# Written-out step orders in place of a scheduler by rough durations, in a pipeline of graphs on one core

**Profile.** One profiled execution on the slowest core, in us unless ns is written; L12 is line 12 of the kernel. 1 busy time (PEld: TensorE's weight loads), 2 busy tenths in 40 slices (PEclk: granted clock), 3 DMA queues, 4 the chain that ended last, 5 costly groups with the idle time before them and its releaser, 6 DMA issues.

```text
span 2943.4 us, 44320 instructions
## 1 busy us (share of the span) xinstructions
PE 2104.0 (71%) x13857; PEld 1211.6 (41%) x13857; DVE 1789.5 (61%) x5240; ACT 1348.5 (46%) x2490; POOL 1123.5 (38%) x1207
## 2 busy tenths in 40 slices
PE   0012713757879886988698877978699879987796
PEld 0011511524446543654355434544465446434243
DVE  5236146676668756885588666966687356337503
ACT  1002512425555664555455545556456445633263
POOL 2747646663760377026712673237501100100000
PEclk9985855878899988999899988999899889988798
DMA  6645946753661366226732575246611221121000
GB/s 186 64 69 94 84 75 139 105 87 85 104 112 51 89 105 126 50 66 107 131 56 80 87 136 60 65 95 117 94 46 57 57 58 41 48 51 29 23 1 8
DMA packets 177888, 230.86 MB, mean 78 GB/s; under 512 B 27327, under 2 KB 123996, under 8 KB 177628
## 3 DMA queue, kind: packets, MB, share of 16 engines
q0 software_dynamic: 33536, 68.75, 23.4%
q1 hardware_dynamic: 144092, 159.02, 19.1%
HBM read 183.76 MB, written 43.52 MB: 77 GB/s over the span
## 4 chain that ended last, share of the span: by engine, by line
PE 32%; DVE 31%; issue 17%; DVEq 5%; ACT 4%; DMA 4%; POOL 4%; SPq 2%; POOLq 0%; ACTq 0%
DVE tmp L1339 10%; PE PA L1695 5%; PE PY L1709 5%; PE PA L1698 5%; PE PH L1646 3%; PE PA L1674 3%; POOL G L905 3%; PE PY L1663 2%; DVEq L973 2%; DVE score L1023 2%; DVE top L1027 2%; DMA HB<-xs_dram 2%; DVE G L1055 2%; DVE res_f L1240 2%; SPq L857 2%
## 5 line engine op out<-in xcount | busy, mean ns | idle before, releaser
L905 POOL DMA_INDIRECT G<-table,slot_idx x792 | 831.8, 1050 | 260.0 <-issue 256.9
L1339 DVE CUSTOM_DVE_ANT_0 tmp<-PA,mask 128x1024 bf16<-128x1024 f32 x512 | 626.6, 1224 | 121.7 <-issue 121.6
L1493 ACT ACTIVATE HB<-PA 128x1024 f32<-128x1024 f32 x512 | 499.5, 1021 | 374.9 <-PE PA L1698 373.8
L1695 PE MATMUL PA<-QS,KS 99*128 99x512 bf16 x1024 | 414.9, 405 | 97.9 <-DVE tmp L1157 38.7
L745 POOL TENSOR_TENSOR pool_pad<-pool_pad 1x1 f32<-1x1 f32 x143 | 27.3, 202 | 1045.6 <-DMA ys_dram<-HB 583.5
L1698 PE MATMUL PA<-identb,mask 128*128 128x128 bf16 x4096 | 418.4, 227 | 0.0
L1674 PE MATMUL PA<-KS,QS 96*128 96x512 bf16 x1024 | 334.7, 416 | 102.5 <-DVE MX L1339 79.7
L1698 PEld LDWEIGHTS PA<-identb,mask 128*128 128x128 bf16 x4096 | 334.3, 102 | 139.0 <-issue 26.7
L1709 PE MATMUL PY<-HB,VS 128*32 128x512 f32 x2048 | 288.3, 637 | 0.2 <-ACT HB L1493 0.2
L741 DVE MEMSET dve_pad<- 1x1 f32 x668 | 39.2, 59 | 367.5 <-DMA G<-table,slot_idx 227.3
L1646 PE MATMUL PH<-W_sb,XT 128*128 x368 | 215.5, 673 | 33.9 <-ACT HB L1475 18.2
(11 more groups left out here) (200 smaller groups left out, 3072.4 us busy)
## 6 DMA issues: line engine op xcount, KB each, us to landing
adjm<-in_adj SPq DMA_DIRECT2D x64, 512.0 KB
adj_sb<-in_adj SPq DMA_DIRECT2D x40, 512.0 KB
G<-table,slot_idx POOLq DMA_INDIRECT x792
parts<-in_adj SPq DMA_DIRECT2D x24, 512.0 KB, 6.5
HB<-xs_dram SPq DMA_DIRECT2D x48, 256.0 KB, 6.3
ys_dram<-HB SPq DMA_DIRECT2D x48, 256.0 KB, 2.3
parts_dram<-parts SPq DMA_DIRECT2D x16, 768.0 KB, 4.0
QS<-parts_dram SPq DMA_DIRECT2D x96, 128.0 KB, 5.7
```

The lines of the kernel that those rows point to most:

```text
L905: pool.indirect_dma_start(G[:, t % 2, s, :], None, table, bass.IndirectOffsetOnAxis(slot_idx[:, t, s:s + 1], axis=0), bounds_check=ROWS - ...
L1339: ins = dve.tensor_tensor_reduce(out=junk, in0=psum(ps, step)[:, :], in1=mask[:, t, :], scale=1.0, scalar=LOWEST, op0=ALU.add, op1=ALU.max ...
L1493: act.activation(HB[:, kc % 2, 2 * pr:2 * pr + 2, :], psum(ps, key)[:, :].rearrange("p (h q) -> p h q", h=2), ACT.Exp, scale=float(D) ** - ...
L1695: pe.matmul(o, KS[0:SROWS + PARTS, h, kc * P:(kc + 1) * P], QS[0:SROWS + PARTS, h, half[qh]], start=True, stop=False)
```

**Old kernel.**

| | before |
|---|---|
| time, median of 3 runs | 2926.72 us (2921.91 to 2933.09) |
| profiled execution: time, span | 2945.09 us, 2943.4 us |
| TensorE busy | 2104.0 us (71%) |
| VectorE busy | 1789.5 us (61%) |
| ScalarE busy | 1348.5 us (46%) |
| GpSimd busy | 1123.5 us (38%) |
| chain that ended last | PE 32%, DVE 31%, issue 17%, DVEq 5%, ACT 4%, DMA 4%, POOL 4% |

**Task.**

```python
def _L0_gnn_ref(A, X, W, b):          # S = 25 first neighbours, gathered, maximum
    scores = jnp.where(A != 0, -arange(N), -inf)
    vals, idx = jax.lax.top_k(scores, S)
    feats = jnp.where(valid[..., None], vmap(lambda x, i: x[i])(X, idx), -inf)
    agg = feats.max(axis=2)           # at least 0 where the degree is <= S
    return relu(concat([X, agg]) @ W + b)

def _L0_ffn_ref(x, ...):              # 8 experts 128-512-128, the best 2 of each row
    out = sum over e of w_dense[:, e] * (gelu(xf @ W1[e] + b1[e]) @ W2[e] + b2[e])

def _L1_gnn_ref(x, adjacency, ...):   # attention, 8 heads of 16, masked by adjacency
    w = softmax(where(adjacency > 0, q @ k.T / sqrt(16), -1e9)); return (w @ v) @ Wo + bo

def _L1_ffn_ref(x, ...):              # router 128-64-6, 6 experts of 3 matrices, all computed
    combined = sum over the best 2 of routing_weight * expert_out

x = x + _L0_gnn_ref(adj, _layernorm(x), ...)
x = x + _L0_ffn_ref(_layernorm(x), ...)
x = x + _L1_gnn_ref(_layernorm(x), adj, ...)
x = x + _L1_ffn_ref(_layernorm(x), ...)
```

**Modification.** The scheduler, its durations and its gates go. The order of steps of each kind of pass is written out as a list of names, nine lists for twelve passes, and most steps have other places in them than the scheduler gave. What a step does, its waits, its buffers and the number of banks stay. The diff is cut to the list of the whole pass, that of the last pass, the core of the scheduler and the callers.

```diff
-COURSE = {
...
+ORDERS = {
...
+    "whole": """
+        load_adj.0 load_mask.0 shift take gT gnn lnv.2 sq.2 ln.2 st.0.0.0 deg.0 class.0 load_res st.0.0.1 gnn_add
+        av.0.0.0 st.0.0.2 av.0.0.1 find.0 qT qk.0 sp.0 st.0.0.3 av.0.0.2 st.0.0.4 av.0.0.3 lnv.1 st.0.0.5 av.0.0.4
+        st.0.0.6 qk.1 sp.1 sq.1 av.0.0.5 load_adj.1 st.0.0.7 av.0.0.6 load_adj.2 st.0.1.0 av.0.0.7 st.0.1.1 ln.1 t0
+        deg.1 av.0.1.0 st.0.1.2 lg0 cha.0 ex.0 av.0.1.1 fina.0.0 class.1 find.1 load_adj.3 st.0.1.3 av.0.1.2 st.0.1.4
+        deg.2 av.0.1.3 st.0.1.5 av.0.1.4 finb.0.0 finc.0.0 class.2 rank dest st.0.1.6 find.2 deg.3 gather.0 pmax.0
+        av.0.1.5 st.0.1.7 class.3 av.0.1.6 st.1.0.0 av.0.1.7 st.1.0.1 av.1.0.0 st.1.0.2 fina.0.1 gather.1 av.1.0.1
+        st.1.0.3 find.3 load_adj.4 deg.4 load_adj.5 av.1.0.2 st.1.0.4 class.4 av.1.0.3 st.1.0.5 av.1.0.4 finb.0.1
+        find.4 finc.0.1 st.1.0.6 av.1.0.5 st.1.0.7 av.1.0.6 deg.5 chb.0 st.1.1.0 pmax.1 class.5 av.1.0.7 projt.0
+        mask.0 st.1.1.1 find.5 load_adj.6 deg.6 wt.0 wc.0 av.1.1.0 st.1.1.2 stack.0 class.6 load_mask.1 av.1.1.1
+        st.1.1.3 av.1.1.2 st.1.1.4 projm.0 av.1.1.3 find.6 st.1.1.5 av.1.1.4 st.1.1.6 fina.1.0 load_adj.7 gather.2
+        proja.0 pmax.2 finb.1.0 s.0.0 s.0.1 s.0.2 s.0.3 mask.1 load_mask.2 av.1.1.5 st.1.1.7 finc.1.0 s.1.0 s.1.1
+        deg.7 s.1.2 av.1.1.6 scatter class.7 s.1.3 mask.2 av.1.1.7 v fina.1.1 b.0 ba.0 finb.1.1 gather.3 finc.1.1
+        load_mask.3 s.2.0 s.2.1 projt.1 projm.1 proja.1 xs.0 lnv.3 s.2.2 xs.1 xT.0 up.0 up.1 ut.0 stack.1 xT.1 s.2.3
+        mask.3 load_mask.4 s.3.0 s.3.1 sq.3 up.2 ut.1 s.3.2 s.3.3 dn.0 up.3 gather.4 ut.2 dn.1 up.4 ln.3 s.0.4 s.0.5
+        t1 xs.2 pmax.3 pmax.4 ut.3 dn.2 r1 up.5 ut.4 s.0.6 s.0.7 dn.3 xT.2 up.6 lg1 sm s.1.4 s.1.5 ut.5 dn.4 up.7 ut.6
+        dn.5 find.7 smx u1.0 ye.0 s.1.6 up.8 ys.0 s.1.7 xs.3 u1.1 u2.0 ut.7 s.2.4 s.2.5 dn.6 up.9 ut.8 cha.1 dn.7 xs.4
+        s.2.6 s.2.7 xT.3 up.10 ut.9 dn.8 s.3.4 ex.1 up.11 ut.10 s.3.5 s.3.6 s.3.7 ye.1 dn.9 up.12 gather.5 mask.4
+        load_mask.5 s.4.0 ut.11 dn.10 up.13 ut.12 pmax.5 dn.11 xT.4 up.14 chb.1 s.4.1 s.4.2 u1.2 gather.6 ut.13 dn.12
+        s.4.3 up.15 wt.1 wc.1 s.4.4 s.4.5 b.1 ba.1 y1.0 s.4.6 s.4.7 mask.5 again ye.2 ys.1 ys.2 ut.14 load_mask.6
+        dn.13 up.16 ut.15 dn.14 up.17 ut.16 dn.15 pmax.6 ye.3 s.5.0 s.5.1 acc1.0 u2.1 u1.3 y1.1 acc1.1 u2.2 gather.7
+        pmax.7 xs.5 xT.5 up.18 ut.17 dn.16 s.5.2 s.5.3 up.19 ut.18 dn.17 s.5.4 s.5.5 up.20 ut.19 s.5.6 s.5.7 dn.18
+        up.21 mask.6 load_mask.7 s.6.0 s.6.1 ys.3 u1.4 y1.2 acc1.2 ut.20 dn.19 ye.4 ys.4 s.6.2 s.6.3 u2.3 up.22 s.6.4
+        ut.21 s.6.5 dn.20 u1.5 s.6.6 s.6.7 y1.3 acc1.3 u2.4 load_x mask.7 s.7.0 u1.6 s.7.1 ut.22 dn.21 dn.22 ye.5
+        s.7.2 y1.4 acc1.4 ys.5 s.7.3 lnv.0 u2.5 s.7.4 collect.0 u1.7 y1.5 u2.6 acc1.5 sq.0 u1.8 y1.6 u2.7 acc1.6 s.7.5
+        u1.9 ln.0 store_x collect.1 y1.7 u2.8 u1.10 y1.8 acc1.7 s.7.6 s.7.7 acc1.8 u2.9 u1.11 y1.9 mparts u2.10 acc1.9
+        y1.10 u2.11 y1.11 acc1.10 acc1.11 store mT mc mix.0 mix.1
+    """,
...
+    "last": """
+        st.0.0.0 st.0.0.1 av.0.0.0 st.0.0.2 av.0.0.1 st.0.0.3 shift take av.0.0.2 st.0.0.4 av.0.0.3 st.0.0.5 av.0.0.4
+        st.0.0.6 av.0.0.5 st.0.0.7 av.0.0.6 st.0.1.0 av.0.0.7 fina.0.0 st.0.1.1 av.0.1.0 st.0.1.2 finb.0.0 finc.0.0
+        av.0.1.1 st.0.1.3 av.0.1.2 st.0.1.4 av.0.1.3 st.0.1.5 av.0.1.4 st.0.1.6 av.0.1.5 st.0.1.7 av.0.1.6 st.1.0.0
+        av.0.1.7 fina.0.1 st.1.0.1 av.1.0.0 st.1.0.2 finb.0.1 av.1.0.1 finc.0.1 st.1.0.3 projt.0 av.1.0.2 st.1.0.4
+        av.1.0.3 st.1.0.5 av.1.0.4 st.1.0.6 av.1.0.5 st.1.0.7 av.1.0.6 st.1.1.0 av.1.0.7 fina.1.0 st.1.1.1 av.1.1.0
+        st.1.1.2 finb.1.0 finc.1.0 av.1.1.1 st.1.1.3 av.1.1.2 st.1.1.4 av.1.1.3 st.1.1.5 av.1.1.4 st.1.1.6 av.1.1.5
+        st.1.1.7 projm.0 proja.0 av.1.1.6 av.1.1.7 fina.1.1 finb.1.1 finc.1.1 projt.1 projm.1 proja.1 lnv.3 sq.3 ln.3
+        t1 r1 lg1 sm smx cha.1 u1.0 u1.1 ex.1 u2.0 u1.2 chb.1 wt.1 wc.1 b.1 ba.1 y1.0 acc1.0 u2.1 u1.3 y1.1 acc1.1
+        u2.2 u1.4 y1.2 u2.3 u1.5 acc1.2 y1.3 u2.4 u1.6 y1.4 u2.5 u1.7 y1.5 acc1.3 acc1.4 acc1.5 u2.6 u1.8 y1.6 acc1.6
+        u2.7 u1.9 y1.7 u2.8 acc1.7 u1.10 y1.8 u2.9 u1.11 y1.9 u2.10 acc1.8 y1.10 u2.11 acc1.9 acc1.10 y1.11 acc1.11
+        store
+    """,
 }
...
-def schedule(att, unit, near, load, ahead):
-    p = planned(att, unit, near, load, ahead)
...
-    while any(h < len(t) for h, t in zip(heads, p.threads)):
-        best = None
-        for n, (h, t) in enumerate(zip(heads, p.threads)):
-            if h == len(t) or not all(g in ended for g in p.gates.get(t[h], [])):
-                continue
-            if tmp_taken and t[h][0] in ("gnn_add", "sp", "s"):
-                continue
-            found = tried(t[h])
-            if found is not None:
-                rank = 20.0 + 30.0 * h / len(t) - LEAD.get(t[h][0], 0.0) if t[h][0] in EXPERTS else n
-                score = (round(found[0], 2), rank)
-                if best is None or score < best[0]:
-                    best = (score, n, *found[1:])
...
+def written(order):
+
+    return [tuple(int(w) if w.isdigit() else w for w in name.split(".")) for name in ORDERS[order].split()]
...
@@ -476,9 +332,9 @@
 class Pass:
 
 
-    def __init__(self, before, att, unit, near, load, ahead):
+    def __init__(self, before, order, att, unit, near, load, ahead):
         self.att, self.unit, self.near, self.load, self.ahead = att, unit, near, load, ahead
-        self.steps = schedule(att, unit, near, load, ahead)
+        self.steps = written(order)
         self.start = dict(before)
         self.place, self.bank, ring = {}, {}, dict(before["ring"])
         count = {}
@@ -667,7 +523,9 @@
         passes = []
         for g in range(-4, GRAPHS):
             parts_of = (g >= 0, 0 <= g + 1 < GRAPHS, 0 <= g + 2 < GRAPHS, 0 <= g + 3 < GRAPHS, g + 4 < GRAPHS)
-            passes.append((g, Pass(state, *parts_of)))
+            order = {-4: "first rows", -3: "first search", -2: "first mixture", -1: "first scores", GRAPHS - 4: "no rows left",
+                     GRAPHS - 3: "no search left", GRAPHS - 2: "no mixture left", GRAPHS - 1: "last"}.get(g, "whole")
+            passes.append((g, Pass(state, order, *parts_of)))
             state = passes[-1][1].after()
 
         def over_passes(eng, body):
```

More of the change, by code:

```diff
@@ L59 @@
 BANKS = {"A": 2, "H": 2, "Y": 2}
-COURSE = {
[L62 to L70, removed]
[4 rows of a table removed]
[L75 to L78, removed]
-}
@@ L81 @@
[L81 to L100, removed]
@@ L103 @@
[L103 to L207, removed]
-        p.gate(("v",), last_av, ("qT",))
-        p.chain([("stack", 0), ("stack", 1)])
-        p.gate(("stack", 0), ("sp", 1), ("st", 1, 0, TILES - 1) if att else None)
-        p.gate(("stack", 1), ("st", 1, 1, TILES - 1) if att else None)
-        line = [("load_mask", 0)]
[L213 to L218, removed]
-            line += [("s", t, h) for h in range(GH if t < HTILES else HEADS)]
-            if t == HTILES - 1:
-                line += [("s", early, h) for early in range(HTILES) for h in range(GH, HEADS)]
-        if att:
-            p.gate(("mask", 0), ("fina", 0, 1))
-            p.gate(("mask", HTILES), ("finc", 1, 1))
-        p.gate(("s", 0, 0), ("stack", 0), ("gnn_add",) if near else None)
-        p.gate(("s", 0, GH), ("stack", 1))
-        p.threads.append(line)
-        p.chain([("s", TILES - 1, HEADS - 1), ("mparts",), ("mT",), ("mc",)])
-        p.threads[-1].pop(0)
-    if att:
-        line = []
-        for k in range(N1 + 2):
-            if k < N1:
-                line.append(("u1", k))
-            if 2 <= k <= N1 + 1:
-                line.append(("y1", k - 2))
-                p.gate(line[-1], ("u2", k - 2))
-            if 1 <= k <= N1:
-                line.append(("u2", k - 1))
-                p.gate(line[-1], ("u1", k - 1))
-        p.threads.append(line)
-        line = [("acc1", k) for k in range(N1)]
-        for k in range(N1):
-            p.gate(("acc1", k), ("y1", k))
-        p.gate(("u1", 0), ("t1",), ("sp", 1) if unit else None)
-        p.gate(("y1", 0), ("ba", 1))
-        line.append(("store",))
-        p.gate(("store",), ("acc1", N1 - 1))
-        p.threads.append(line)
-    if load:
-        p.threads.append([("gather", t) for t in range(TILES)])
-    if near:
-        p.threads.append([("scatter",), ("collect", 0), ("collect", 1)])
-        p.gate(("scatter",), ("dest",), ("gather", 1) if att and load else None)
-        p.gate(("collect", 0), ("pmax", TILES - 2) if load else None)
-        for q in range(QUADS):
-            p.gate(("xs", q), ("scatter",), ("xT", q - 2) if q >= 2 else last_av)
-            p.gate(("xT", q), ("xs", q), ("lg0",), ("up", HTILES * (q - 1) - 1) if q >= 2 else None)
-            p.gate(("ye", q), ("dn", min(HTILES * (q + 1), BLOCKS) - 1), ("ys", q - 2) if q >= 2 else None)
-            p.gate(("ys", q), ("ye", q))
-            p.gate(("collect", 0), ("ys", q))
```

(89 more changed lines are left out.)

109 lines of the change are left out of this document (added), and 4 rows, old and new, of the table COURSE.

**Outcome.** Faster: a run takes 5.0% less time than it did.

The changed kernel takes 2781.41 us (median of 4 runs, 2776.58 to 2793.45) against 2929.9 us before: a ratio of 0.9501, interval 0.9462 to 0.9541, so 148.5 us or 5.0% less. The forecast was 2850 us.

What follows compares the result with a forecast made beforehand. The prediction held that no single engine bounds the pass, each taking its queue strictly in order. From 2927 us it took 55 us of search waits and 21 us at pass ends: about 2850 us, 8 times in 10 between 2760 and 2935.

Steps and rivals of the forecast that it cites:

- a fifth of the search waits, about 55 us: VectorE before pmax or find: a fifth of 227.3 us waiting for gathered rows and 64.8 us for the degree class saved.
- the filling passes: Passes whose gathers GpSimd issues one by one; the forecast left them as they are.
- The end of the pass: TensorE's waits for mparts (4.16 us) and mT's stacked rows (2.60 us) mostly filled: 3.5 us in about six passes, 21 us.
- The other side: Late gathers or loads block queues: one more 8.1 us wait in each of seven passes, nothing gained, 2984 us; slower 0.16.
- instructions keep their number: Whole kernel: instructions keep their number and size; the change only moves waits.

**Why the prediction was right, and where it was too small.**

**The main cause.** The gain is idle time of TensorE, which its queue spent waiting for steps of other engines. In the four whole passes together its busy time hardly moved and the rest fell from 223.7 to 136.1 us; first the row before, then after:

```profile
core 0: us, PE busy (x) PEld busy (x) DVE busy (x) ACT busy (x) POOL busy (x), PEclk, DMA share, GB/s
672.20:1919.40 1247.20, 1023.53 (x6938) 603.26 (x6937) 888.80 (x2605) 683.15 (x1254) 563.93 (x596) 0.91 0.48 90
666.60:1825.00 1158.40, 1022.26 (x6924) 582.28 (x6922) 891.87 (x2605) 665.00 (x1244) 558.79 (x596) 0.94 0.50 97
```

The written order makes the attention part of a pass about 20 us shorter (168.8 to 148.5 us up to the first mixture block in the second whole pass), and its second part does not give that back (139.6 to 142.3 us). Both parts are needed. With the written order up to the first block alone, in the four whole passes, the kernel took 2894.9 us, 33 us less than before; with the written second part alone 2913.4 us, 14 us less. In their profiles the four whole passes lost 30.6 and 8.2 us; with both parts the same passes lose 88.8 us. In the first of these two spliced kernels the part up to the block lasted 146.3 us in the second whole pass, but then VectorE stood 4.11 and 4.78 us for gathered rows, with the scores behind it in its queue, and TensorE stood 3.63 and 8.02 us for those scores. That the place of the search in the second part makes the difference is read from these waits; it was not tried by itself.

**The direction was right, and the mechanism only in part.** The forecast was that the written orders put `pmax` behind later steps and spread `find`, both search steps on VectorE, and so spare its waits. That steps of the search stand in VectorE's queue ahead of what TensorE needs is borne out. The Trainium skill (PSUM — Partial Sum Buffer, Engine vs sequencer instructions) says that the queues of ScalarE, VectorE and GpSimd are strict first-in, first-out. The traces agree: with `rank` moved, TensorE's transposes for `finc.0.1` ended by 1046.7 us, but `finc.0.1`, VectorE's division by the softmax sums, began at 1053.5 us, behind `find.2`. With all search steps put back near the scheduler's places in an otherwise written order, VectorE waited 226.6 us for gathered rows (166.9 us in the changed kernel, 227.3 before), the first block started 31 us later in a pass, and the kernel took 2978.8 us, more than before. But the waits of VectorE are not the price, as the next paragraphs show.

**What was wrong: the term "a fifth of the search waits, about 55 us".** It is taken from 292 us of VectorE's waits for rows and degree classes over the whole span. Of these, 195.6 us lie in the filling passes, which the forecast leaves as they are; the four whole passes held 75.9 us. There they fell to 19.1 us, by 56.8 us (over the whole span by 84.1 us); that this is close to 55 us is an accident. The rows of the four whole passes before, then after, then with the interleaving of the main streams (the products of attention, scores and both mixtures) put back near the scheduler's:

```profile
DVE dve_pad L741 <- DMA G<-table,slot_idx: 54.3, 9, 10.0
DVE dve_pad L741 <- ACT degree_class L1422: 21.6, 13, 5.4
```

```profile
DVE dve_pad L599 <- DMA G<-table,slot_idx: 18.6, 3, 6.9
DVE dve_pad L599 <- ACT degree_class L1280: 0.5, 2, 0.4
```

```profile
DVE dve_pad L605 <- ACT degree_class L1286: 3.0, 3, 2.0
```

With the streams put back these waits were down to 3.0 us, and the kernel took 2930.2 us, as before; with the written order up to the first block alone they were 80.8 us, and it took 33 us less than before. So time does not follow them. The price is what they hold up on TensorE. Nor can TensorE's waits be added as if each could be had by itself. With twenty steps moved to where TensorE had waited, 34 us of waits in a pass, the kernel took 2930.4 us, no less than before; with `rank` alone moved, its wait fell from 38.7 to 7.7 us and the time by 3.6 us. TensorE came sooner to the next step whose producer lay in the same VectorE queue. With `pmax.0` and `find.2` also moved behind `finc.0.1` the kernel took 2937.0 us: TensorE then stood 6.85 us in the second whole pass for `proja`, which adds the attention's output and comes later in that queue.

**The end of the pass: the total was met, not its parts.** The forecast gave 21 us for `mparts` ahead of the last steps of the second mixture, 3.5 us in each of about six passes. With `mparts`, `mT` and `mc` behind them again the kernel took 2802.0 us, 20.6 us more than the changed kernel (27 us by the ratios). But in the profiles only 4.8 us of that lie in the four whole passes, where the forecast had 14 us, and 14.3 us in the last four. In the scheduler's order the same move, among the twenty, gained nothing that can be seen. That the sum came out is partly luck.

**The filling passes were rightly left at nothing** (5.6 us of the spans), **but the last four passes were left out too**, apart from their ends, and they gave 57.3 us. Of these, 47.9 us came from the three passes that hold no search at all, so no wait for gathered rows can explain them. The last pass alone went from 177.4 to 158.1 us. In it two of TensorE's three longest waits before were these, the second of them before the first `st`:

```profile
PE PH L1608 <- DVE wts L1209: 7.4, 1, 7.4
...
PE PA L1695 <- DMA QS<-mT: 3.8, 1, 3.8
```

Both are gone after: the router's `smx` and `cha.1` now stand ahead of the first `u1` and `ex.1` ahead of the first `u2`, and `mparts`, `mT` and `mc` stand earlier in the pass before. With the side chains near the scheduler's places again both waits were back and the last pass took 177.8 us; with the end of the pass alone put back the second was back, 3.8 us.

**The other side did not come about.** A new wait of the feared size, 8.1 us, did come in the changed kernel, in each of the four whole passes: TensorE stands before `class.0`, its first degree-class product, for the bank that `gnn_add` empties, 8.4 us in the second and 30.1 us in all four. The shorter waits elsewhere outweigh it: in the same passes the wait for `rank`'s bank fell from 29.5 to 7.2 us and that for the sorted rows from 19.1 to 3.3 us. Mixing orders of two origins can come out slower than either: with the side chains put back the kernel took 3094.9 us, and with the search put back 2978.8 us.

**What stays open:** which few moves inside the attention part carry its 20 us. None that was tried alone brought the first block forward by more than 2.5 us in the mean of the whole passes (166.7 us with `rank` moved, 169.2 before). The order of a list also sets which step gets which PSUM bank, and no run separates that from the places in VectorE's queue. The forecast held that instructions keep their number; ten loads of ScalarE's activation tables, 12.8 us, went, and no run removes them alone. They do not suffice, as the kernel with the streams put back has the same 80 loads and took 2930.2 us. The gains of the last four passes were not taken apart by runs other than those on the side chains and on the end of the pass.

**What to carry to other kernels.**

Where several engines work through fixed orders, a wait in the trace names the place where an engine happens to stand, not what the wait is worth: take it away alone and see whether the lead is still there at the next common point, here the start of the first block. A lead must be followed to the end of the stage; it is lost at the first step whose producer lies in a queue that has not become shorter. Steps that depend on slow gathers are better placed where their data has landed, even if the engine that gathers then stands idle, as GpSimd did for 17.21 us here; but an order without such waits need not be faster, so ask what stands behind them.

**What was not expected of the hardware.**

From the first `st` of the last pass on, TensorE runs the same 1113 instructions in both kernels. Before, the stretch lasts 174.1 us and they keep TensorE busy for 146.8 us; after, it lasts 159.6 us and they take 142.0 us (the window of after also holds the ends of three earlier ones). First the stretch before, then after:

```profile
2769.30:2943.40 174.10, 146.80 (x1113) 77.67 (x1113) 32.95 (x133) 85.50 (x99) 0.00 (x0) 0.91 0.01 4
```

```profile
2632.00:2791.60 159.60, 142.07 (x1116) 75.69 (x1114) 35.35 (x142) 85.28 (x99) 0.00 (x0) 0.95 0.03 8
```

So of the 14.5 us between them 4.8 us are less busy time, with a granted clock of 0.95 instead of 0.91 in the mean, and 9.7 us are less idle time, most of it the wait of 7.4 us. The rest of the pass's gain lies ahead of the first `st`.

Before, the clock had fallen to its lower level (1.2 GHz) some 30 us ahead of the pass, in a stretch in which TensorE was busy for 21.68 of 37.5 us, and rose 6.7 us into it; after, it stood at its upper level (2.4 GHz) from 2595.2 to 2735.0 us. The rows before, then after:

```profile
2735.20:2772.70 37.50, 21.68 (x58) 4.75 (x58) 28.42 (x70) 1.02 (x1) 0.00 (x0) 0.50 0.07 23
2772.70:2868.50 95.80, 92.89 (x903) 47.87 (x900) 5.50 (x11) 61.60 (x64) 0.00 (x0) 1.00 0.00 1
```

```profile
2595.20:2735.00 139.80, 128.71 (x1080) 67.73 (x1078) 44.33 (x124) 76.08 (x84) 0.00 (x0) 1.00 0.03 9
```

A higher granted clock does not always show as less busy time: in the four whole passes it rose from 0.91 to 0.94, and the busy time stayed at 1023.5 and 1022.3 us.
